# A decoder layer: softmax denominators and router logits computed as wide matmuls on four column groups

**Profile.** The page is one execution under the profiler, slowest core; times in us unless marked ns, Lnnn a source line. Parts: engine busy times, 40 slices in busy tenths (PEclk is TensorE's granted clock), DMA queues, the critical chain, the costliest instruction groups (busy, mean ns, idle before and its releaser), DMA issues. The chain is left out here.

```text
span 1990.9 us, 29443 instructions
## 1 busy us (share of the span) xinstructions
PE 1818.3 (91%) x11426; PEld 1005.5 (51%) x11426; DVE 1129.7 (57%) x2408; ACT 782.1 (39%) x1210; POOL 391.0 (20%) x404
## 2 busy tenths in 40 slices
PE   3778999999999999999999999999999839999997
PEld 2336335534643554356335634653464426776866
DVE  6636874697579657856884697569645620201111
ACT  1033563455245525543553356345526403122030
POOL 1003201500330033004201500240033010322304
PEclk8779999999999999999999999999999859999999
DMA  7304001400140022004001500140000032332422
GB/s 256 76 12 131 2 2 44 131 1 2 44 131 2 22 78 76 2 22 140 14 2 35 139 1 2 32 131 2 1 19 1 12 127 81 74 91 63 99 55 32
DMA packets 101259, 108.70 MB, mean 55 GB/s; under 512 B 9111, under 2 KB 95969, under 8 KB 101128
## 3 DMA queue, kind: packets, MB, share of 16 engines
q1 hardware_dynamic: 87232, 87.07, 14.9%
q0 software_dynamic: 9984, 12.75, 3.6%
q10 hardware_dynamic: 3920, 7.19, 1.0%
HBM read 70.85 MB, written 38.34 MB: 55 GB/s over the span
## 5 line engine op out<-in xcount | busy, mean ns | idle before, releaser
L621 ACT ACTIVATE pr_x<-psum,key_bias,k_inv 128x512 f32<-128x512 f32 x416 | 299.9, 773 | 205.3 <-PE psum L884 204.8
L1160 DVE TENSOR_TENSOR xn_x<-xn_x,pr_x 128x1024 f32<-128x1024 f32 x240 | 292.1, 1217 | 32.4 <-ACT pr_x L621 29.9
L884 PE MATMUL psum<-qT,xk 64*64 64x512 f32 x2176 | 293.3, 611 | 2.0 <-DVE sumT_x L1165 1.6
L895 PE MATMUL psum<-pr_x,xv 64*64 64x512 f32 x2176 | 284.1, 592 | 0.0
L605 ACT ACTIVATE pr_s<-psum 128x512 f32<-128x512 f32 x320 | 174.1, 610 | 189.7 <-PE psum L747 102.8
L1035 DVE TENSOR_REDUCE nmax<-psum 128x1 f32<-128x512 f32 (+3 forms) x512 | 219.8, 485 | 35.8 <-PE psum L747 25.9
L1413 DVE TENSOR_TENSOR oe<-psum,b 128x512 f32<-128x512 f32 x24 | 16.6, 692 | 275.1 <-PE psum L1367 275.1
L1318 ACT ACTIVATE hT<-psum,b 128x384 f32<-128x384 f32 x128 | 74.4, 581 | 237.6 <-PE psum L1355 237.6
L1355 PE MATMUL psum<-xeT,w 128*128 128x384 f32 x512 | 166.6, 488 | 0.0
L1367 PE MATMUL psum<-w,hT 128*128 128x256 f32 x768 | 166.4, 379 | 0.0
L1367 PEld LDWEIGHTS psum<-w,hT 128*128 128x128 f32 x768 | 146.0, 190 | 20.7
(11 more groups left out here) (224 smaller groups left out, 2438.2 us busy)
## 6 DMA issues: line engine op xcount, KB each, us to landing
w<-in_L_ffn_w SPq DMA_DIRECT2D x16, 1024.0 KB, 9.8
parts<-pr_s SPq DMA_DIRECT2D x48, 256.0 KB, 4.1
q_stack<-parts SPq DMA_DIRECT2D x48, 256.0 KB, 4.7
k_stack<-parts SPq DMA_DIRECT2D x48, 256.0 KB, 4.8
cb<-in_ctx SPq DMA_DIRECT2D x8, 1152.0 KB
xe<-expert_in SPq DMA_DIRECT2D x8, 792.0 KB, 6.3
expert_in<-xn_x ACTq DMA_DIRECT2D x12, 512.0 KB, 8.8
xn_s<-in_x SPq DMA_DIRECT2D x8, 512.0 KB, 4.7
```

Of the source, the lines that this page charges most:

```text
L621: nc.scalar.activation(pr_x[:, (2 * i + hh) % NPX, :], SX(k - 2 + hh), ACT.Exp, bias=bias, scale=k_inv[:, j * XH + h:j * XH + h + 1]).then ...
L884: mm(dst[to:to + XD, :], xk[lo:lo + XD, hp, j * P + to:j * P + to + XD], qT[lo:lo + XD, hp, :], start=True, stop=True, tile_position=(lo, to),
L895: mm(SUMS[rt][to:to + XD, :], xv[lo:lo + XD, j, 2 * hp + hh, :], pr_x[lo:lo + XD, (2 * i + hh) % NPX, :], start=j == 0, stop=j == KT - 1, ...
L1160: V.tensor_tensor(added, both_heads(i - 1) if j == 1 else added, both_heads(i), ALU.add).then_inc(tiles_added.sem, 1)
```

**Starting point.**

| what | before |
|---|---|
| time, median of 3 runs | 1991.86 us |
| profiled execution | 1992.61 us, its span 1990.9 us |
| TensorE matmul busy | 1818.3 us, 91% of the span |
| VectorE / ScalarE / GpSimd busy | 57% / 39% / 20% |
| matmuls with the denominators (L905) | 29.6 us busy, 256 instructions |
| matmuls with the router logits (L928) | 17.3 us busy, 128 instructions |
| TensorE waiting for the choice of experts (L934) | 11.1 us in 8 waits, the longest 4.2 us |

**Computes.**

```python
x = x + self_attn(layernorm(x))                    # 16 heads of 16, causal
# cross-attention, 4 heads of 64; keys: 1601 context rows (masked) and the 512 tokens themselves
attn = softmax(where(mask, einsum('bhid,bhjd->bhij', qn, kn), -max))
x = x + einsum('bhij,bhjd->bhid', attn, v) @ Wo.T + bo
# experts: N = 4096 tokens, E = 8, K = 2, C = 768 rows for each expert
probs = softmax(layernorm(x) @ w_router)
gate, eidx = top_k(probs, 2)                       # gate is then normalised to a sum of 1
pos = cumsum(one_hot(eidx), axis=0) - 1            # the row's place within its expert; kept if < C
y = sum over k of gate * (relu(rows @ w1 + b1) @ w2 + b2)[eidx, pos]
```

**Modification.** The denominators were matmuls with 128 columns of `added` as weights and one column of ones moving. Now 32 columns of ones are the weights and 128 columns of `added` move, each of the four token tiles on its own column group; VectorE copies the result (x_den), and x_head transposes it with two transposes and takes one column in 32. The router logits are made likewise: router weights padded to 32 columns, the tokens moving on four column groups (r_wide), a copy, one transpose (r_logits). The order in TAIL changes with it: s_head 1 stands ahead of x_T, r_places and r_slots behind s_head 2 and sc_k 1, s_head 3 behind sc_k 6.

```diff
-    put(KT - 1 + HEAD_LAG, "x_head", 0)
+    put(KT - 1 + HEAD_LAG, "x_den", 0)
+    put(KT + HEAD_LAG, "x_head", 0)
...
-        ("x_head", 1), *units(20, 20), ("s_sums", 1), *units(21, 21), ("x_T",), ("s_head", 1), *units(22, 22), ("x_out",),
-        ("r_stats",), *units(23, 24), ("sc_k", 5), *units(25, 26), ("r_norm",), *units(27, 29), ("sc_k", 3), ("sc_k", 7),
-        ("r_T",), *units(30, 31), ("r_logits",), ("r_best",), ("s_sums", 2), *units(32, 39), ("r_places",),
-        ("s_head", 2), ("r_slots",), ("s_sums", 3), ("sc_k", 1), ("s_head", 3), ("sc_k", 6), ("s_outT",), ("sc_k", 2),
-        ("s_out",)]
+        ("x_den", 1), *units(20, 20), ("s_sums", 1), ("x_head", 1), *units(21, 21), ("s_head", 1), ("x_T",), *units(22, 23),
+        ("x_out",), ("r_stats",), *units(24, 24), ("sc_k", 5), *units(25, 26), ("r_norm",), *units(27, 28), ("sc_k", 3),
+        ("sc_k", 7), ("r_T",), *units(29, 30), ("r_wide",), *units(31, 31), ("r_logits",), ("r_best",), ("s_sums", 2),
+        *units(32, 39), ("s_head", 2), ("sc_k", 1), ("r_places",), ("r_slots",), ("s_sums", 3), ("sc_k", 6), ("s_head", 3),
+        ("sc_k", 2), ("s_outT",), ("s_out",)]
...
-        router = sb("router", [P, C, E])
+        router = sb("router", [P, C, HEAD_ROWS])
...
+        den = xnT_x[:, 0, 0:2 * P]
...
-                    elif name == "x_head":
+                    elif name == "x_den":
 
                         dst = bank()
                         pe.wait_ge(tiles_added.sem, tiles_added.of(sec.x, (i + 1) * (KT - 1)))
                         for hh in range(2):
                             for t in range(T):
-                                lo = hh * S + t * P
-                                last = mm(dst[:, 2 * t + hh:2 * t + hh + 1], added[:, lo:lo + P], ones[:, 0:1],
-                                          start=True, stop=True)
+                                lo = t * HEAD_ROWS
+                                last = mm(dst[lo:lo + HEAD_ROWS, hh * P:(hh + 1) * P], ones[:, 0:HEAD_ROWS],
+                                          added[:, hh * S + t * P:hh * S + (t + 1) * P], start=True, stop=True,
+                                          tile_position=(0, lo), skip_group_check=True)
+                                if hh:
+                                    last.then_inc(g_ready.sem, 1)
+                    elif name == "x_head":
+                        dst = bank()
+                        whole("x_den", i)
+                        for hh in range(2):
+                            last = turn(dst[:, hh * P:(hh + 1) * P], den[:, hh * P:(hh + 1) * P], ident[:])
                         last.then_inc(g_ready.sem, 1)
...
-                    elif name == "r_logits":
+                    elif name == "r_wide":
                         whole("r_T", 0)
                         dst = bank()
-                        for t in range(T):
-                            for ch in range(C):
-                                last = mm(dst[:, t * E:(t + 1) * E], xnT_x[:, ch, t * P:(t + 1) * P],
-                                          router[:, ch, :], start=ch == 0, stop=ch == C - 1)
-                        last.then_inc(g_ready.sem, 1)
+                        for ch in range(C):
+                            for t in range(T):
+                                lo = t * HEAD_ROWS
+                                last = mm(dst[lo:lo + HEAD_ROWS, 0:P], router[:, ch, :], xnT_x[:, ch, t * P:(t + 1) * P],
+                                          start=ch == 0, stop=ch == C - 1, tile_position=(0, lo), skip_group_check=True)
+                                if ch == C - 1:
+                                    last.then_inc(g_ready.sem, 1)
+                    elif name == "r_logits":
+                        whole("r_wide", 0)
+                        turn(bank()[:, 0:P], sumT_x[:, 0:P], ident[:]).then_inc(g_ready.sem, 1)
...
+                    elif name == "x_den":
+                        V.tensor_copy(den, took(HEADS_UP)[:, 0:2 * P]).then_inc(g_taken.sem, 1)
                     elif name == "x_head":
 
                         over = rec["x"][:].rearrange("p (t h) -> p t h", t=T)
-                        V.reciprocal(rec["x"][:], took()[:, 0:2 * T]).then_inc(g_taken.sem, 1)
+                        V.reciprocal(rec["x"][:].rearrange("p (t h) -> p h t", t=T),
+                                     took()[:, 0:2 * P].rearrange("p (h t k) -> p h t k", h=2, t=T)[:, :, :, 0]
+                                     ).then_inc(g_taken.sem, 1)
...
+                    elif name == "r_wide":
+                        V.tensor_copy(sumT_x[:, 0:P], took(HEADS_UP)[:, 0:P]).then_inc(g_taken.sem, 1)
                     elif name == "r_logits":
-                        lg = took()[:, 0:T * E].rearrange("p (t e) -> p t e", t=T)
+                        lg = took()[:, 0:P].rearrange("p (t k) -> p t k", t=T)[:, :, 0:E]
```

More of the change, by code:

```diff
@@ L42 @@
 MAXROW = NPART * HS
-MADE, PADS = 29, 6
+MADE, PADS = 30, 6
 DVE_STEPS = {"s": 8, "x": 35}
@@ L117 @@
 TAIL = [*units(16, 16), ("x_sums", 32), *units(17, 17), ("x_sums", 33), *units(18, 18), ("sc_k", 4), *units(19, 19),
-        ("x_head", 1), *units(20, 20), ("s_sums", 1), *units(21, 21), ("x_T",), ("s_head", 1), *units(22, 22), ("x_out",),
-        ("r_stats",), *units(23, 24), ("sc_k", 5), *units(25, 26), ("r_norm",), *units(27, 29), ("sc_k", 3), ("sc_k", 7),
-        ("r_T",), *units(30, 31), ("r_logits",), ("r_best",), ("s_sums", 2), *units(32, 39), ("r_places",),
-        ("s_head", 2), ("r_slots",), ("s_sums", 3), ("sc_k", 1), ("s_head", 3), ("sc_k", 6), ("s_outT",), ("sc_k", 2),
-        ("s_out",)]
+        ("x_den", 1), *units(20, 20), ("s_sums", 1), ("x_head", 1), *units(21, 21), ("s_head", 1), ("x_T",), *units(22, 23),
[3 more added lines that the diff above has]
+        ("sc_k", 2), ("s_outT",), ("s_out",)]
 PRODUCTS = {"l_T": C, "sc_T": 1, "l_q": T // 2, "s_T": C, "s_q": C, "s_v": 1, "l_qT": C,
-            "s_max": 1, "s_maxT": 1, "x_T": C, "s_head": 1, "x_head": 2, "x_out": T // 2, "r_T": C, "r_logits": 1,
+            "s_max": 1, "s_maxT": 1, "x_T": C, "s_head": 1, "x_den": 1, "x_head": 2, "x_out": T // 2, "r_T": C,
+            "r_wide": 1, "r_logits": 1,
             "s_sums": 1, ("l_ss", 0): 2, ("l_ss", 2): 2, "r_places": 1, "s_outT": C, "s_out": T // 2}
@@ L133 @@
           "l_stats", "l_norm", "l_sq", "l_qss", "l_qn", "r_stats", "r_norm", "r_best")
-PRODUCT_SIGNALS = {**PRODUCTS, "s_sums": HEADS_UP, **{("l_ss", i): 1 for i in range(2 * C)}}
+PRODUCT_SIGNALS = {**PRODUCTS, **{n: HEADS_UP for n in ("s_sums", "x_den", "r_wide")}, **{("l_ss", i): 1 for i in range(2 * C)}}
 SCORE_SIGNALS = {**SCORES, "x_scores": 2 * COL_TILES}
@@ L308, in attention_and_routing @@
         tick = sb("tick", [1, 16])
-        vtick = sb("vtick", [1, 4])
+        vtick = tick[:, 12:16]
         psum = ctx.enter_context(nc.psum_tensor("psum", [P, 8, 512], F32))
@@ L362, in attention_and_routing @@
             LOADS.append((spread[n][:], a[src].partition_broadcast(P)))
-        LOADS.append((router[:], a["L0_ffn_w_router"].rearrange("(c p) n -> p c n", p=P)))
+        LOADS.append((router[:, :, 0:E], a["L0_ffn_w_router"].rearrange("(c p) n -> p c n", p=P)))
         for i, n in enumerate(("g", "b")):
@@ L391, in _ @@
                 sp.dma_start(dst, a["L0_xattn_" + n].rearrange("(t p) n -> p t n", p=P)).then_inc(sems["raw_loaded"], 16)
-            sp.wait_ge(sems["constants_made"], 3)
+            sp.wait_ge(sems["constants_made"], 4)
             for dst, src in LOADS[::2]:
@@ L453, in _ @@
             nc.gpsimd.memset(ln_x[:], 0.0).then_inc(made, 1)
+            nc.gpsimd.memset(router[:], 0.0).then_inc(made, 1)
             nc.gpsimd.memset(nmax_pad[:], 0.0).then_inc(made, 1)
@@ L469, in _ @@
                            allow_small_or_imprecise_dtypes=True).then_inc(made, 1)
-            pool.wait_ge(made, 16 + E)
+            pool.wait_ge(made, 17 + E)
             for m, op, fill, _, sign in zero_in:
@@ L563, in _ @@
         def _(act):
-            act.wait_ge(sems["constants_made"], 3)
+            act.wait_ge(sems["constants_made"], 4)
             for dst, src in LOADS[1::2]:
```

**Estimate beforehand.** TensorE was taken to bound the turns where the change acts. Savings of 22 us, less 9 us for r_places and 3 us for shorter covers, were netted at about 11 us: 1980 us predicted, range 1969 to 1990 us.

**After the run.** Change in run time: +0.76%.

The changed kernel takes 2004.82 us (median of 5 runs, 2002.29 to 2006.35) beside 1991.42 us for the kernel before (5 runs, 1986.7 to 1993.33): a ratio of 1.0076, 95% interval 1.0060 to 1.0091. It is slower by some 13 us, where 1980 us was forecast.

A forecast was written before the change was run, and what follows sets the result against it.

The forecast's parts named there:

- What the wide forms save on TensorE, 22 us: Denominators about 0.8 us a pair, 13 us over 16 pairs; logits 1.1 us, 9 us over eight elements; together 22 us.
- What it saves there counts nearly in full: Main loop and tail: TensorE bounds the turns and idles only in short gaps, so its saved time counts nearly in full.
- Shorter covers ahead of x_T and x_out, 3 us: Tail, s_head 1 now ahead of their copies on VectorE: shorter cover costs an estimated 0.4 us a turn, 3 us.
- r_places moved behind s_head 2, 9 us: End of tail: the wait it filled stays, idle, and r_places costs its own 1.27 us in seven turns, 9 us.
- The clock as the way to slower: Longer idle keeps clock low over sc_k and sums: 2.5 us a turn, 17 us, ending at 1998 us; slower 0.09.

**Why the prediction was wrong.**

The main cause of the measured 13 us loss is the new order at the end of the tail. Put alone into the kernel before, it cost 16 us (2008.42 us beside 1992.55 us, ratio 1.0081); taken out of the changed kernel, with all wide matmuls kept, it gave 14 us back (1990.79 us, ratio 0.9988 to the kernel before). Two waits make it up. With r_places alone put back ahead of s_head 2 the kernel took 1996.26 us, 8.6 us less: its matmuls had filled part of the wait for the choice of experts, and behind it they cost their own time while TensorE stands idle for 2.81 us. With the key blocks (sc_k) alone put back it took 1998.01 us, 6.8 us less: a block between s_outT and s_out had covered VectorE's copies, and without it TensorE waits 0.9 us in each turn.

- *What the wide forms save on TensorE, 22 us: held.* The denominators fell from 1.70 us to 0.57 us and two transposes, the logits from 1.88 us to 0.58 us and one. Their matmuls and transposes together were busy for 46.9 us before and for 25.3 us after. Four column groups did run side by side.
- *"What it saves there counts nearly in full": failed.* With both wide forms and the old end order the kernel was only 0.12% under the kernel before (interval 0.01% to 0.23%), so about 2 us of 22 us reached the end. The denominators alone gave nothing (1991.15 us, ratio 1.0001), the logits alone 7 us (1985.81 us). By the trace, two waits that the prediction did not have took most of it. Ahead of the transposes of the sums in x_head TensorE waits 7.9 us, and nothing before. In the main loop the denominators, 1.70 us long, had covered the time in which VectorE empties the bank that these need, and the transposes that stand there now, 0.38 us, do not; in the tail x_head now stands right behind the sums of self-attention whose bank it needs, where it stood ahead of them. Ahead of r_T it waits 5.9 us more, because two blocks of scores moved out of the 5.35 us that lie between x_out and r_T in every turn, whatever TensorE does in them. The prediction took short gaps as a sign that saved time would count; the work that it shortened or moved was what kept them short. VectorE was not overloaded: in the 17 us around the first x_head of a turn it was busy 14.0 us both before and after, while TensorE went from 15.9 to 15.0 us. The Trainium skill, in TensorEngine Tiling (Array Packing), section Performance Considerations, says that tiling speeds up TensorE but not the emptying of PSUM; the trace agrees in x_head, where the waits of 0.49 us and 0.63 us end when VectorE has taken a product from its bank.
- *Shorter covers ahead of x_T and x_out, 3 us: held.* The waits there grew by 1.5 us and 1.2 us over the whole kernel.
- *r_places moved behind s_head 2, 9 us: held*, with 8.6 us measured when it alone was put back. The reason was right too: the wait stayed, from the third group's sums in self-attention to s_head 2 it is 9.1 us in both kernels in the turn that was compared. The Trainium skill, in TensorE: Matmul & The Clock Gate, section "Architectural detail: the array is 16× 32×32, not 1× 128×128", calls VectorE's queue strictly first in, first out; the trace agrees: the copy that s_head 2 needs starts at 334.06 us, behind the last step of the choice at 333.86 us.
- *The key blocks moved ahead of s_outT: missing from the sum.* They were in the diff, and the wait that they uncovered ahead of s_out cost 6.8 us.
- *The clock as the way to slower: did not come so.* The total came out on the other side, but not by this mechanism. Each turn still has a low stretch behind the wait, which now slows a key block (3.24 us instead of 1.88 us) where it slowed the fourth group's sums (3.47 us instead of 2.36 us), while the third group's sums, 3.7 to 4.05 us in six of the seven turns before, ran in 2.36 us in all seven. The mean granted clock was 0.955 before and 0.957 after.

So the sum failed at two terms: the savings, put down at 22 us, or 19 us after the 3 us for x_T and x_out, of which about 2 us were left; and the cover of s_out, which was put at nothing and cost 6.8 us. (The terms as forecast, 22 less 9 less 3, make 10 us, where the prediction has about 11.) The parts measured alone, 16 us for the order, 7 us gained by the logits, nothing from the denominators, add up to 9 us where 13 us were measured; each has an interval of 3 to 4 us either way. The traces show one overlap: from the third group's sums to s_out a turn became 0.9 us shorter with the logits alone, 0.7 us with the denominators alone, and only 0.6 us with both.

**What to carry to other kernels.**

Where one engine's list is walked in order beside another's, a saving counts only down to the next wait for the other engine: before pricing it in full, look what the work that is to be shortened covers now, not only how long the gaps are. Here, in the main loop, 1.70 us of denominators had covered the emptying of a bank. When a step is moved, price what it covered at its old place as well as what it costs at the new one; here two moved covers cost 8.6 and 6.8 us, and two moved blocks of scores 5.9 us of waiting. And try the order of a change apart from its arithmetic: put alone into the kernel before, the order showed the whole loss.

**What the runs showed of the hardware.**

The clock also fell behind a stretch in which TensorE was busy all the time. In the kernel before, the logits in the second turn (128 columns of weights, 8 columns moving) show 1.79 us busy of 1.80 us at full clock, and in the 3.90 us behind them the granted clock is 0.56:

```profile
507.80:509.60 1.80, 1.79 (x16) 1.79 (x16) 0.00 (x0) 0.00 (x0) 0.00 (x0) 1.00 0.00 0
509.70:513.60 3.90, 3.90 (x33) 1.42 (x32) 0.38 (x2) 0.00 (x0) 0.00 (x0) 0.56 0.00 0
```

The sums behind the logits were slow in 12 of 21 turns in the three profiled executions with such logits, and in none of 35 turns in the five with 128 columns moving. Why it was 12 and not all is not settled. What the wide logits saved so was lost again in part: with them alone, the next low stretch took up to 4.5 us for sums that had taken at most 3.5 us in the first six turns of the kernel before.
